# First expert layer of a four-stage model: rows scattered chunk by chunk to fixed expert regions, 31 unrolled tiles, results added to the residual in DRAM

## The chip, the cores and the metric

The kernel runs on one core of a Trainium2 chip. The metric is the device time of one execution in microseconds; the median of three runs of the kernel before is 4082.99 us (4080.82 to 4083.83). The profile is of one more execution. Numbers of the text are microseconds unless something else is said.

## The reference

The model takes `x` (4 sequences of 256 tokens in a state space form) and `txt` (4 sequences of 512 tokens of width 256), joins them to 4 x 768 = 3072 tokens, and passes them through five blocks: a state space block, a linear attention (delta) block, causal attention with an expert layer, a time-mixing block with an expert layer, and a last expert layer of 32 experts. The change is in the third block. After the attention it does:

```python
x = x + attn_out
nx2 = _layernorm(x, ln2_w, ln2_b)
gate_logits = nx @ gate_W                       # nx is nx2 here; 8 experts
topk_vals, topk_idx = jax.lax.top_k(gate_logits, 2)
gate_w = jax.nn.softmax(topk_vals, axis=-1)
for e in range(8):
    h = jax.nn.gelu(nx @ fc1_w[e].T + fc1_b[e])     # width 1024
    y = h @ fc2_w[e] + fc2_b[e]
    moe_out = moe_out + y * dense_gates[..., e:e + 1]
return x + moe_out
```

Every token thus goes to two of eight experts, and the residual gets its own sum, the attention's output, two weighted expert results and a bias that depends on the gates. All of it is fp32.

## The kernel before

The program is a list of stages on one core; each stage is one or more blocks, in which every engine has its own list of instructions, and ends in `round_end` (L52): the semaphores are cleared and all engines meet at a barrier. Where GpSimd has issued DMAs, `round_end(swdge=True)` also resets its DMA queue. The 3072 tokens lie in SBUF as 24 tiles of 128 rows (`g.h`, the residual; `NC = 6` chunks of `NB = 4` tiles). The third block, `layer0_ffn` (L2387), has these parts after the attention itself:

- `attn_finish` (L1090): loads constants in a block of its own, then runs a hardware loop of three rounds with two chunks each. A chunk is transposed on TensorE (L1128), multiplied by the output weights (L1136), added up and normalised on VectorE (L1185, `layernorm` L94, L1189, L1190), transposed again (L1143) and multiplied by the gate weights (L1148). ScalarE copies the transposes out of PSUM (L1159 to L1164), and GpSimd adds to the residual and keeps the normalised rows in `g.z` (L1169, L1173, L1175).
- `top2_gates` (L1199): for all 24 tiles at once, the top two (`pick_top`), the softmax of the two, and per chunk the bias term, by a product of the gates with the bias table (L1217, L1224), added to `g.h` (L1253).
- `top2_slots` (L1945): counts the tokens of every expert, works out a slot for each (token, expert) pair so that the experts follow each other in tiles of 256 rows, and then GpSimd scatters the rows to DRAM (`scr_slots`) with 48 indirect DMAs of 128 rows (L2027). The weights of the first four tiles are loaded meanwhile (L1973, L2101).
- `experts_gelu` (L2118): a block that loads the rows of eight tiles (L2106), then a hardware loop of four rounds with eight tiles each, 32 in all. TensorE transposes a tile (L2163), computes the first layer (L2176), and one tile later the second (L2188). ScalarE does the gelu out of PSUM (L2199); VectorE copies transposes and results (L2209, L2219); SP stores results to `scr_y_slots` and loads weights (2 MB a tile, four tiles ahead) and rows. Each round ends in a barrier.
- `top2_combine` (L2033): 48 indirect DMAs on GpSimd gather the two results of every token (L2050), and VectorE adds them, weighted, to `g.h` (L2064).

The last stage, `layer1_ffn`, is built differently, and its code is like that of the change: `route_and_scatter` ranks each chunk as it comes (L1565 to L1568), scatters it with indirect DMAs (L1646) while the next is at work, and stores pad rows behind each expert's rows (L1537); `sparse_experts` (L1742) is 224 unrolled tiles of 128 rows, whose results GpSimd adds to one of three tables in DRAM by an indirect DMA with an addition (L1893); `take_sums` (L1900) loads the tables and adds them to `g.h`.

## Time and profile before

| | us |
|---|---|
| median of three runs | 4082.99 |
| profiled execution, its own time | 4079.29 |
| its span (first to last instruction) | 4077.5 |
| TensorE busy | 2622.2 (64%) |
| VectorE busy | 1957.2 (48%) |
| GpSimd busy | 964.7 (24%) |
| ScalarE busy | 964.4 (24%) |
| mean granted TensorE clock | 0.771 of full |

The engines are PE (TensorE matmul), PEld (its weight loads), DVE (VectorE), ACT (ScalarE), POOL (GpSimd) and SP (SyncE, which issues DMAs). Busy shares are means over very different stages, so they don't say what bounds one of them. The granted clock is 0.5 (1.2 GHz) or 1.0 (2.4 GHz) at any moment; a number between is a mean. An fp32 matmul shows as two records. In the timeline a row stands for a run of like instructions, "x32" is how many, and the number in brackets is how long the engine sat idle before, and who released it.

### The profile page before, as it was taken

How to read it: one execution, taken by the hardware profiler on the slowest of the kernel's cores; microseconds unless marked ns; L12 is line 12 of the kernel's file. 1: busy time of each engine (PE TensorE's matmuls, PEld its weight loads, DVE VectorE, ACT ScalarE, POOL GpSimd, SP SyncE). 2: the span in 40 equal slices, each digit the busy share in tenths (PEclk: the TensorE clock that was granted, in tenths of full speed). 3: DMA queues.
4: the chain of work that ended last, by engine and by line, in shares of the span. 5: the costliest groups of instructions: out<-in, count | busy, mean ns of one | idle time of the engine just before them, and what ended most of it. 6: DMA issues, size and time to landing. Idle time of an engine off the chain costs nothing. (4 is left out here: it accounts for less than half of the span.)

```text
span 4077.5 us, 46344 instructions
## 1 busy us (share of the span) xinstructions
PE 2622.2 (64%) x13636; PEld 2029.1 (50%) x13636; DVE 1957.2 (48%) x5115; ACT 964.4 (24%) x2074; POOL 964.7 (24%) x824
## 2 busy tenths in 40 slices
PE   0368889883489976199997232230888536479993
PEld 0246677662245545188886122220777424257772
DVE  8456666667666644101011577770222245245554
ACT  0122221221346641022221111110222101034441
POOL 0011111110100012400001200004111347768883
PEclk9976665556779986599998555665999856789997
DMA  6010000001354400444445100007444573478887
GB/s 244 8 34 0 0 0 0 0 0 43 68 68 58 60 8 0 169 157 158 178 158 193 56 8 8 8 15 278 171 165 168 188 289 126 159 135 151 149 149 176
DMA packets 252354, 408.16 MB, mean 100 GB/s; under 512 B 73516, under 2 KB 200568, under 8 KB 238376
## 3 DMA queue, kind: packets, MB, share of 16 engines
q1 hardware_dynamic: 199976, 316.75, 25.4%
q0 software_dynamic: 52224, 89.56, 10.0%
q8 instruction: 71, 1.16, 0.1%
q14 instruction: 83, 0.68, 0.1%
HBM read 259.69 MB, written 146.23 MB: 100 GB/s over the span
## 5 line engine op out<-in xcount | busy, mean ns | idle before, releaser
L1893 POOL DMA_INDIRECT scr_acc<-me_y,me_ids x224 | 348.9, 1558 | 96.9 <-issue 52.0
L1053 DVE TENSOR_REDUCE ah_max<-banks 128x1 f32<-128x640 f32 (+4 forms) x224 | 208.1, 953 | 119.4 <-PE banks L942 119.1
L2176 PE MATMUL banks<-eg_xT,eg_w 128*128 128x256 f32 x1024 | 234.3, 388 | 6.8 <-DVE eg_xT L2209 3.5
L1793 PE MATMUL banks<-me_w_all,me_xT 128*128 x896 | 231.8, 381 | 0.3 <-issue 0.3
L2188 PE MATMUL banks<-eg_w,eg_hT 128*128 128x256 f32 x1024 | 225.6, 379 | 0.0
L1034 ACT ACTIVATE ah_probs<-banks 128x512 f32<-128x512 f32 x336 | 191.5, 596 | 131.6 <-PE banks L973 80.0
L2050 POOL DMA_INDIRECT l_tc_y<-scr_y_slots,l_pos x96 | 93.2, 971 | 545.9 <-PEq L2039 517.3
L2176 PEld LDWEIGHTS banks<-eg_xT,eg_w 128*128 128x128 f32 x1024 | 199.2, 195 | 37.3 <-issue 9.1
L1646 POOL DMA_INDIRECT scr_rows<-me_rows,rg_pos x192 | 184.8, 963 | 106.8 <-issue 61.7
L2188 PEld LDWEIGHTS banks<-eg_w,eg_hT 128*128 128x128 f32 x1024 | 192.7, 190 | 25.2
L2199 ACT ACTIVATE eg_hT<-banks,eg_w 128x256 f32<-128x256 f32 x256 | 121.2, 473 | 295.9 <-PE banks L2176 295.9
L488 PE MATMUL banks<-dn_vg,dn_masked 128*128 128x33 f32 x768 | 179.8, 402 | 0.0
L488 PEld LDWEIGHTS banks<-dn_vg,dn_masked 128*128 128x128 f32 x768 | 170.3, 328 | 14.4 <-issue 11.9
L1875 DVE COPY me_y<-banks 128x256 f32<-128x256 f32 x224 | 95.0, 424 | 166.0 <-DMA scr_acc<-me_y,me_ids 153.4
L623 DVE SCALAR_TENSOR_TENSOR dn_expo<-banks,dn_cum,dn_masks 128x128 f32<-128x128 f32 x384 | 108.0, 344 | 110.7 <-PE banks L467 110.5
L1793 PEld LDWEIGHTS banks<-me_w_all,me_xT 128*128 128x128 f32 x896 | 153.6, 191 | 12.4 <-issue 0.7
L2295 PE MATMUL banks<-ec_xk,ec_w 128*128 128x256 f32 x512 | 134.7, 423 | 25.7 <-DVE ec_xr L2361 12.8
L529 ACT ACTIVATE dn_decay<-dn_expo 128x512 f32<-128x512 f32 x96 | 60.5, 630 | 381.4 <-DVE dn_expo L623 381.4
L258 PE MATMUL banks<-ssm_fine,ssm_left 128*32 x512 | 37.8, 260 | 172.9 <-DVE ssm_left L250 172.9
L1809 PE MATMUL banks<-me_w_all,me_hT 128*128 x448 | 147.7, 411 | 0.8 <-DVE me_y L1875 0.6
L970 PE MATMUL banks<-ah_q,ah_k 99*128 99x256 bf16 (+3 forms) x672 | 134.6, 278 | 16.6 <-ACT ah_probs L1034 9.7
L2383 POOL TENSOR_TENSOR ec_k<-ec_relu 128x1024 f32<-128x1024 f32 x32 | 60.6, 1894 | 319.2 <-ACT ec_relu L2335 319.2
(528 smaller groups left out, 5637.9 us busy)
## 6 DMA issues: line engine op xcount, KB each, us to landing
ec_w<-in_m_w SPq DMA_DIRECT2D x36, 1282.0 KB, 6.1
eg_w<-in_m_w SPq DMA_DIRECT2D x36, 1028.0 KB, 5.1
eg_w<-in_m_w SPq DMA_DIRECT2D x36, 1024.0 KB, 7.1
me_x<-scr_rows SPq DMA_DIRECT2D x224, 146.0 KB
scr_slots<-ssm_zeros SPq DMA_DIRECT2D x5, 4096.0 KB
ec_x<-scr_slots SPq DMA_DIRECT2D x40, 512.0 KB, 6.5
me_w_all<-in_m_w SPq DMA_DIRECT2D x4, 3072.0 KB, 24.2
eg_x<-scr_slots SPq DMA_DIRECT2D x40, 256.0 KB, 6.9
```

The source lines that it names most:

```text
L488: mm = pe.matmul(ps[:, f, at:at + E1], Mb[:, n % 2, 2 * f + j, :], vg[:, b, 4 * f + r, :], start=True, stop=True)
L970: mm = pe.matmul(ps[:, 4 + n % 2, at:at + hi - lo], k6[:, G % 4, hh, kb * P:(kb + 1) * P], q6[:, G % 4, hh, lo:hi], start=True, stop=not diag)
L1034: act.activation(probs[:, p * 512:(p + 1) * 512], ps[:, 4 + step % 2, :], ACT.Exp).then_inc(e_done, 1)
L1053: dve.tensor_reduce(mx[:, G % 2, qc, heads[0]:heads[0] + k], src, AX_X, ALU.max).then_inc(pair_free[n % 2], 1)
L1646: pool.indirect_dma_start(g.scr_rows, at, t.rows[:, c * NB + b, :], None).then_inc(scattered, 16)
L1793: mm = pe.matmul(ps[:, 2 + i % 2, 0:2 * P], xT[:, i % 3, d], w, start=(d == 0), stop=(d == DC - 1))
L1809: pe.matmul(ps[:, 6 + i % 2, 0:D], hT[:, i % 2], w, start=True, stop=True).then_inc(y_psum, 1)
L1893: pool.indirect_dma_start(g.scr_acc[i % NACC], at, y[:, i % YRING], None, compute_op=ALU.add).then_inc(added[i % NACC], 16)
L2176: mm = pe.matmul(ps[:, k % 4, 0:TS], wA[:, i % AHEAD, d * F + f * P:d * F + (f + 1) * P], xT[:, i % 2, d, :], start=(d == 0), stop=(d == D ...
L2188: mm = pe.matmul(ps[:, 4 + h, 0:D], hT[:, (i - 1) % 2, f, h * P:(h + 1) * P], wB[:, (i - 1) % AHEAD, f * D:(f + 1) * D], start=(f == 0), s ...
L2199: act.activation(hT[:, i % 2, f, :], ps[:, (i * FC + f) % 4, 0:TS], ACT.Gelu, bias=wA[:, i % AHEAD, DC * F + f:DC * F + f + 1]).then_inc(h ...
L2295: mm = pe.matmul(ps[:, k % 2, 0:TS], w[:, i % AHEAD, at:at + P], xk[:, i % 2, d, :], start=(d == 0), stop=(d == DC - 1))
```

## The change

`layer0_ffn` no longer uses the slot tables, `top2_slots` and `top2_combine`. In their place:

- `attn_finish` and `top2_gates` become one unrolled block, pipelined over six chunks. For every chunk VectorE chooses the two experts, TensorE ranks the chunk's tokens against those seen so far (`rank_products`), and GpSimd scatters the rows, now with their gates and their token number behind them (268 floats), to the expert's own region of `scr_rows0`. Each expert's region has room for all tokens (`TT_CAP`), so a row's place is known as soon as its rank is. SP stores each finished chunk of the residual to `scr_h` in DRAM, and at the end pad rows behind each expert's last row. `tile_table`, at the end, works out for every tile its expert and first row (about 16 small operations, of which one product on TensorE, as in `route_and_scatter` before).
- `experts_gelu` is one unrolled block of 31 tiles (the most that can be needed). Its weights are first loaded in it. VectorE picks each row's gate and multiplies the result by it, and GpSimd adds the rows to `scr_h` by an indirect DMA with an addition, two per tile, where the next tile's wait for both of this one's.
- `sums_back` loads the residual back from DRAM.

The eight-expert layer of the fourth block keeps the old code. The diff, cut to its core (the removed functions stand above; the parts of `attn_finish` that are left out transpose, project, normalise and copy as before, with one buffer where there were two for the transposes):

```diff
+TT_CAP = SEQ * NB + 256
+TT_MAX = (2 * NC * NB * P + NE * (TS - 1)) // TS
...
+    def store_pads(self, sp, scr, pads_ready, sem):
+        sp.wait_ge(pads_ready, 1)
+        for e in range(NE + 1):
+            if e < NE:
+                at = sp.value_load(self.pad_row[0:1, e:e + 1], min_val=0, max_val=NE * TT_CAP)
+                dst = scr[bass.ds(at, TS)]
+            else:
+                dst = scr[NE * TT_CAP:NE * TT_CAP + TS]
+            sp.dma_start(dst.rearrange("(h p) n -> p h n", p=P), self.pad[:]).then_inc(sem, 16)
+        return NE + 1
...
+    def rank_products(self, pe, o, sel, n):
+        for b in range(n):
+            ob = o[:, b * NE:(b + 1) * NE]
+            pe.matmul(ob, self.tri[:, 0:P], sel[:, b], start=True, stop=False)
+            for k in range(b):
+                pe.matmul(ob, self.tri[:, P:2 * P], sel[:, k], start=False, stop=False)
+            mm = pe.matmul(ob, self.tri[:, P:2 * P], self.seen[:], start=False, stop=True)
+        return mm
...
+def attn_finish(nc, g, t):
...
+        NCONST = 16 * 8
+        out = ps[:, 2:4, :].rearrange("p k n -> p (k n)")
+        with nc.Block() as block:
+            @block.sync
+            def _(sp):
+                for dst, n in ((wo[:], "at_wo"), (gw[:], "m0_gate"), (rows[:], "af_rows"), (b2[:], "m0_b2")):
+                    sp.dma_start(dst, g.d[n]).then_inc(consts_loaded, 16)
+                t.load_consts(sp, g, consts_loaded)
+                for c in range(NC):
+                    sp.wait_ge(h_ready, c + 1)
+                    dst = g.scr_h[c * NB * P:(c + 1) * NB * P].rearrange("(b p) n -> p b n", p=P)
+                    sp.dma_start(dst, g.h[:, c]).then_inc(h_stored, 16)
+                n = t.store_pads(sp, g.scr_rows0, pads_ready, pads_stored)
+                sp.wait_ge(pads_stored, 16 * n)
+                sp.wait_ge(h_stored, 16 * NC)
...
+                def ranks(c):
+                    pe.wait_ge(sel_ready, c + 1)
+                    if c >= 1:
+                        pe.wait_ge(gT_ready, c)
+                    t.rank_products(pe, ps[:, 7, :], sel, NB).then_inc(rank_psum, 1)
+
+                def biases(c):
+                    pe.wait_ge(g_ready, c + 1)
+                    for b in range(NB):
+                        mm = pe.transpose(ps[0:NE, 7, b * P:(b + 1) * P], gt[:, b, :], g.ident[:])
+                    mm.then_inc(gT_psum, 1)
+                    pe.wait_ge(gT_ready, c + 1)
+                    if c >= 1:
+                        pe.wait_ge(h_ready, c)
+                    for b in range(NB):
+                        mm = pe.matmul(ps[:, 4 + b // 2, (b % 2) * D:(b % 2 + 1) * D], gT[:, b * P:(b + 1) * P], b2[:],
+                                       start=True, stop=True)
+                    mm.then_inc(bias_psum, 1)
...
+                for c in range(NC + 1):
+                    if c + 1 < NC:
+                        turn_a(c + 1)
+                        project(c + 1)
+                    if c < NC:
+                        turn_n(c)
+                        logits(c)
+                    if c >= 1:
+                        ranks(c - 1)
+                        biases(c - 1)
+                pe.matmul(ps[:, 6, 0:NE], t.tri[:, P:2 * P], t.seen[:], start=True, stop=True).then_inc(total_psum, 1)
+                pe.wait_ge(diag_ready, 1)
+                pe.matmul(ps[:, 0, 0:2 * P], t.tri[:, P:2 * P], t.diag[:].rearrange("p k n -> p (k n)"), start=True, stop=True
+                          ).then_inc(table_psum, 1)
...
+                for c in range(NC + 1):
+                    if c < NC:
+                        pool.wait_ge(x1_ready, 2 * (c + 1))
+                        pool.tensor_tensor(g.h[:, c], g.h[:, c], x1s[:, c % 2], ALU.add).then_inc(h_added, 1)
+                        if c + 2 < NC:
+                            start_x1(c + 2)
+                    if c >= 1:
+                        pool.wait_ge(placed, c)
+                        for b in range(NB):
+                            for k in range(2):
+                                n = (c - 1) * NB + b
+                                at = bass.IndirectOffsetOnAxis(pos[:, n, k:k + 1], axis=0)
+                                pool.indirect_dma_start(g.scr_rows0, at, t.rows[:, n, :], None).then_inc(scattered, 16)
+                pool.wait_ge(scattered, 16 * 2 * NB * NC)
...
+                def choose(c):
+                    dve.wait_ge(lg_psum, c + 1)
+                    dve.tensor_copy(lg[:].rearrange("p b e -> p (b e)"), ps[:, 6, 0:NB * NE]).then_inc(lg_read, 1)
+                    dve.wait_ge(lg_read, c + 1)
+                    if c >= 1:
+                        dve.wait_ge(rank_psum, c)
+                    pick_top(dve, link, lg[:], 2, v8[:], sel[:], eq[:], cum[:], cnt[:], ones[:])
+                    dve.engine_nop().then_inc(sel_ready, 1)
+                    if c >= 1:
+                        dve.wait_ge(gT_psum, c)
+                    dve.tensor_tensor(lg[:], lg[:], bc(v8[:, :, 0:1], [P, NB, NE]), ALU.subtract).then_inc(lg_ready, 1)
+                    link(dve.tensor_reduce(t.csum[:], sel[:].rearrange("p b e -> p e b"), AX_X, ALU.add))
+                    dve.wait_ge(rank_psum, c + 1)
+                    dve.tensor_tensor(t.seen[:], t.seen[:], t.csum[:], ALU.add)
+                    link(dve.tensor_tensor(rank[:], ps[:, 7, 0:NB * NE].rearrange("p (b e) -> p b e", b=NB),
+                                           bc(t.e_cap.unsqueeze(1), [P, NB, NE]), ALU.add))
+                    dve.wait_ge(e_ready, c + 1)
+                    link(dve.tensor_tensor(val[:], gt[:], sel[:], ALU.mult))
+                    link(dve.tensor_reduce(cnt[:], val[:], AX_X, ALU.add))
+                    link(dve.reciprocal(cnt[:], cnt[:]))
+                    link(dve.tensor_tensor(gt[:], val[:], bc(cnt[:].unsqueeze(2), [P, NB, NE]), ALU.mult))
+                    dve.engine_nop().then_inc(g_ready, 1)
+                    dve.tensor_copy(t.rows[:, c * NB:(c + 1) * NB, D:D + NE], gt[:])
+                    link(dve.tensor_tensor(val[:], rank[:], sel[:], ALU.mult))
+                    for b in range(NB):
+                        op = dve.max(posf[:, c % 2, b, :], val[:, b, :])
+                    link(op)
+                    dve.tensor_scalar(pos[:, c * NB:(c + 1) * NB, :], posf[:, c % 2, :, 0:2], -1.0, None, ALU.add).then_inc(placed, 1)
+
+                def add_biases(c):
+                    dve.wait_ge(bias_psum, c + 1)
+                    dve.wait_ge(h_added, c + 1)
+                    hc = g.h[:, c].rearrange("p b n -> p (b n)")
+                    dve.tensor_tensor(hc, hc, ps[:, 4:6, :].rearrange("p k n -> p (k n)"), ALU.add).then_inc(h_ready, 1)
...
+                for c in range(NC + 1):
+                    if c < NC:
+                        sums_and_norm(c)
+                    if c >= 1:
+                        choose(c - 1)
+                        if c >= 2:
+                            add_biases(c - 2)
+                add_biases(NC - 1)
+                tile_table(dve, link, t, (t.e_cap, t.at_tile, t.i_no), total_psum, diag_ready, table_psum, pads_ready,
+                           ps[:, 6, 0:NE], ps[:, 0, :], g.ident[:], TT_CAP)
+        s.round_end(swdge=True)
...
+def experts_gelu(nc, g, t):
...
+    XR, WR, NTL = 4, 4, TT_MAX
...
+                def load_rows(i):
+                    if i >= XR:
+                        sp.wait_ge(xT_psum, i - XR + 1)
+                        sp.wait_ge(w_ready, i - XR + 1)
+                    at = sp.value_load(t.row[0:1, i:i + 1], min_val=0, max_val=NE * TT_CAP)
+                    sp.dma_start(x[:, i % XR], g.scr_rows0[bass.ds(at, TS)].rearrange("(h p) n -> p h n", p=P)
+                                 ).then_inc(x_loaded[i % XR], 16)
+
+                def load_weights(i):
+                    if i >= WR:
+                        sp.wait_ge(y_psum, 2 * (i - WR + 1))
+                    e = sp.value_load(t.expert_no[0:1, i:i + 1], min_val=0, max_val=NE - 1)
+                    for w, n in ((wA, "m0_w1"), (wB, "m0_w2")):
+                        sp.dma_start(w[:, i % WR], g.d[n][bass.ds(e, 1)].rearrange("o p n -> p (o n)")
+                                     ).then_inc(w_loaded[i % WR], 16)
+                load_rows(0)
+                load_weights(0)
+                for i in range(1, XR):
+                    load_rows(i)
+                for i in range(1, NTL):
+                    load_weights(i)
+                    if i + XR - 1 < NTL:
+                        load_rows(i + XR - 1)
...
+                def weights(i):
+                    for h in range(2):
+                        op = dve.scalar_tensor_tensor(pick[:, i % 2, h], e_no[:], t.expert[:, i:i + 1], x[:, i % XR, h, D:D + NE],
+                                                      ALU.is_equal, ALU.mult)
+                    op.then_inc(picked, 1)
+                    if i >= 4:
+                        dve.wait_ge(added, 32 * (i - 3))
+                    dve.wait_ge(picked, i + 1)
+                    dve.tensor_copy(ids[:, i % 4], x[:, i % XR, :, D + NE].bitcast(I32))
+                    dve.tensor_reduce(wsel[:, i % 4], pick[:, i % 2], AX_X, ALU.add).then_inc(w_ready, 1)
+
+                def results(i):
+                    if i >= 2:
+                        dve.wait_ge(added, 32 * (i - 1))
+                    dve.wait_ge(w_ready, i + 1)
+                    for h in range(2):
+                        dve.wait_ge(y_psum, 2 * i + h + 1)
+                        dve.tensor_scalar(y[:, i % 2, h], ps[:, 4 + h, 0:D], wsel[:, i % 4, h:h + 1], None, ALU.mult
+                                          ).then_inc(y_ready, 1)
...
+            @block.gpsimd
+            def _(pool):
+                for i in range(NTL):
+                    if i >= 1:
+                        pool.wait_ge(added, 32 * i)
+                    for h in range(2):
+                        pool.wait_ge(y_ready, 2 * i + h + 1)
+                        at = bass.IndirectOffsetOnAxis(ids[:, i % 4, h:h + 1], axis=0)
+                        pool.indirect_dma_start(g.scr_h, at, y[:, i % 2, h], None, compute_op=ALU.add).then_inc(added, 16)
+                pool.wait_ge(added, 32 * NTL)
+        s.round_end(swdge=True)
+
+
+def sums_back(nc, g):
+    with Scope(nc) as s:
+        back = s.sem("sb_back")
+        with nc.Block() as block:
+            @block.sync
+            def _(sp):
+                for c in range(NC):
+                    src = g.scr_h[c * NB * P:(c + 1) * NB * P].rearrange("(b p) n -> p b n", p=P)
+                    sp.dma_start(g.h[:, c], src).then_inc(back, 16)
+                sp.wait_ge(back, 16 * NC)
+        s.round_end()
...
 def layer0_ffn(nc, g):
     with Scope(nc) as s:
-        g.gates0, g.sel0 = s.sb("gates0", [P, NC, NB, NE]), s.sb("sel0", [P, NC, NB, NE])
-        slot_tables(g, s, "l0_")
+        t = RoutedRows(s, "l0_", D)
         with Scope(nc) as n:
             g.z = n.sb("l0_z", [P, NC, NB, D])
-            with Scope(nc) as t:
-                g.v = t.sb("l0_v", [P, NC, NB, 16, 32])
+            with Scope(nc) as v:
+                g.v = v.sb("l0_v", [P, NC, NB, 16, 32])
                 attn_project(nc, g)
                 attn_heads(nc, g)
-                attn_finish(nc, g)
-            with Scope(nc) as w:
-                ld = TileLoads(g, w, "eg_", D, ("m0_w1", "m0_w2"))
-                top2_slots(nc, g, "l0_", g.sel0[:], g.gates0[:], lambda t: g.z[:, t // NB, t % NB, :], (), D, ld)
-                experts_gelu(nc, g, ld)
-                top2_combine(nc, g, "l0_", ld)
+                attn_finish(nc, g, t)
+        experts_gelu(nc, g, t)
+    sums_back(nc, g)
...
```

## Rows read from the trace of the kernel before

**Rows 1.** Busy time by stretch: us, busy us (instructions) of each engine, granted clock, DMA share, GB/s.
```profile
430.00:530.00 100.00, 82.17 (x340) 66.18 (x339) 67.42 (x191) 22.70 (x47) 17.79 (x24) 0.60 0.00 0
1491.40:1722.50 231.10, 93.64 (x364) 78.42 (x364) 80.91 (x283) 22.66 (x37) 80.58 (x66) 0.57 0.18 67
1722.50:2219.80 497.30, 468.07 (x2176) 408.02 (x2176) 49.92 (x100) 126.32 (x260) 0.00 (x0) 0.97 0.47 170
2219.80:2287.70 67.90, 0.00 (x0) 0.00 (x0) 20.07 (x48) 0.03 (x1) 46.60 (x48) 0.50 0.37 116
3380.00:3386.90 6.90, 6.28 (x29) 6.28 (x30) 2.17 (x9) 0.00 (x0) 5.07 (x7) 0.50 0.29 108
3586.00:4020.00 434.00, 405.86 (x2016) 308.04 (x2016) 244.68 (x1120) 195.04 (x672) 347.30 (x223) 0.99 0.87 146
```

**Rows 2.** Timeline, last of 48 scatters and first row load: start, us, engine, line.
```profile
1714.93 0.96 POOL L2027 DMA_INDIRECT scr_slots<-l_z,l_pos  x1 [0.30 <-issue]
1722.48 17.08 SPq L2106 DMA_DIRECT2D eg_x<-scr_slots  x10
```

**Rows 3.** Timeline of TensorE, first round of eight tiles and start of the second.
```profile
1729.35 9.16 PE L2176 MATMUL banks<-eg_xT,eg_w 128*128 128x256 f32 x32 [0.87 <-DVE eg_xT L2209]
...
1811.11 7.07 PE L2176 MATMUL banks<-eg_xT,eg_w 128*128 128x256 f32 x32
...
1825.36 7.07 PE L2176 MATMUL banks<-eg_xT,eg_w 128*128 128x256 f32 x32
1832.27 13.98 PE L2188 MATMUL banks<-eg_w,eg_hT 128*128 128x256 f32 x64
1850.65 1.11 PE L2163 MATMUL banks<-ident,eg_x 128*128 128x128 f32 x4 [4.41 <-PEq L64]
```

**Rows 4.** Timeline, the pieces of a chunk's work in attn_finish and top2_gates.
```profile
1503.08 7.89 PE L1136 MATMUL banks<-af_wo,af_aT 128*128 128x256 f32 x32
...
1508.01 1.41 DVE L98 BATCH_NORM_STATS2 af_stats<-af_x 128x6 f32<-128x256 f32 x4
...
1516.50 1.97 PE L1143 MATMUL banks<-ident,af_nx 128*128 128x128 f32 x8 [5.53 <-DVE af_nx L1190]
...
1519.65 3.59 PE L1148 MATMUL banks<-af_gw,af_nT 128*128 128x8 f32 x16 [1.17 <-ACT af_nT L1164]
...
1622.88 19.58 PE L1224 MATMUL banks<-af_b,tg_gT 8*128 8x256 f32 x48 [0.76 <-ACT tg_gT L1234]
1625.43 1.22 DVE L1253 TENSOR_TENSOR h_res<-h_res,banks 128x1024 f32<-128x1024 f32 x1 [7.21 <-PE banks L1224]
```

**Rows 5.** Timeline, last layer: a small VectorE step, pad stores, last scatter, next block.
```profile
3376.92 0.19 DVE L691 TENSOR_TENSOR rg_gsel<-rg_gsel,rg_geq 128x32 f32<-128x32 f32 x1
...
3530.74 37.08 SPq L1537 DMA_DIRECT2D scr_rows<-rg_pad  x30
...
3575.17 0.96 POOL L1646 DMA_INDIRECT scr_rows<-me_rows,rg_pos  x1 [0.30 <-issue]
...
3585.50 0.34 SPq L1764 DMA_DIRECT2D me_e_no<-in_m_marks  x1
3586.60 3.67 SPq L1770 DMA_DIRECT2D me_x<-scr_rows  x4
```

**Rows 6.** DMA issues: KB each, median us from issue to landing.
```profile
eg_w<-in_m_w SPq DMA_DIRECT2D x36, 1024.0 KB, 7.1
```

**Rows 7.** Line L1893: POOL idle before it for an earlier addition (us, times).
```profile
  DMA scr_acc<-me_y,me_ids: 3.2, 8
```

**Rows 8.** Line L2101 (weight loads): us from issue to landing.
```profile
DMA to landing us min/median/max: 4.7/6.2/23.4
```

**Rows 9.** Timeline, last layer: its last addition and the loads of the sums.
```profile
4020.39 1.55 POOL L1893 DMA_INDIRECT scr_acc<-me_y,me_ids  x1 [0.30 <-issue]
4032.28 22.16 SPq L1912 DMA_DIRECT2D mt_acc<-scr_acc  x18
4039.28 3.74 DVE L1922 TENSOR_TENSOR h_res<-h_res,mt_acc 128x1024 f32<-128x1024 f32 x3 [22.24 <-DMA mt_acc<-scr_acc]
```

521 lines of the change are left out of this document (266 added, 255 removed).

## The prediction

> **What bounds the kernel now.** The profiled execution took 4079.29, of which the span is 4077.5; the median of the runs shown is 4082.99, 3.7 more, and I add that 3.7 at the end. The change lies within one stretch of the span, so I read the busy time by stretch first and then the timeline at the stretch's edges. The third block, after its attention, has three parts [rows 1]: 231.1 us of attention output, gates and scatter (from 1491.4), 497.3 of expert tiles (from 1722.5) and 67.9 of gathers and weighted sums (from 2219.8, until the next stage starts at 2287.7). The reader is to see there that each has another limit. In the first no engine is busy for half of the time (PE 93.6, DVE 80.9, POOL 80.6 of 231.1) and the clock is 0.57: its steps run one after the other. The last 67 us of it are the 48 scatters alone, 1.26 apart, with the last issued at 1714.93 and the row loads at 1722.48 [rows 2]. In the second PE is the bound, 468.1 of 497.3 at clock 0.97. In the third PE is idle and DVE works 20 of 68: it goes at the pace of GpSimd's 48 gathers. Nothing of the next stage runs beside any of this, since a barrier ends each part, so what a part loses or gains is lost or gained by the whole.
>
> **Part A, chunks, ranks and scatter in one block (231.1 before).** I walk through the new block with the durations at the low clock and count from 1491.4.
> Start: eight constant loads in place of four, but no block of their own. I take first work at 7.6 after the start, and 6 to 9 as its ends.
> First chunk: transposes 2.0, copies 1.2 (the idle time before L1148), projection 4.0 (16 of the 32 records of L1136 in 7.89), one addition 0.7, normalisation 8.4 (1508.01 to 1516.45) [rows 4]: its rows are ready at 23.9. The second chunk's are ready 9.8 later (two additions and 8.4), at 33.7.
> Choice for a chunk: after DVE has normalised chunk c, PE must transpose it (2.0), wait for the copies (1.2) and make the logits (3.6) before, in its own order, it ranks chunk c-1 [rows 4]. A ranking of four tiles, 14 products, took 6.28 in the last layer (the stretch from 3380 [rows 1]). So the ranks are there 13.1 after the normalisation. DVE, whose choice is about 16 steps of 0.2 [rows 5], has waited some 9 us by then; the choice is hidden under PE, and if that cover went it would cost 3.4 per chunk. After the ranks DVE has about 2.3 (gates, products, places) and then the bias addition, 1.2 [rows 4]. Then it normalises the next, 9.8. Period: 13.1 + 2.3 + 1.2 + 9.8 = 26.4. PE's own work in a period is 2.0 + 4.0 + 2.0 + 3.6 + 6.3 + 0.7 + 3.3 (bias, 8 of the 48 records of L1224 in 19.58) = 21.9, with about 3.6 of copies that it waits for: 25.5, so PE and DVE are nearly tied. I take 26.0. POOL has two additions (4.7) and eight scatters (10.1, 1.26 each as in rows 2) in a period, 14.8, and is hidden: this is where 50 of the 60 us of scatters go.
> First choice: PE still has two projections before it, which I put at 1544.6 for its end; chunk 2 is normalised at 1554.4, chunk 5 three periods later, at 1632.4. Choice of chunk 4 to 1649; choice of chunk 5 with nothing before the ranks: 3.4 + 6.3 + 1.3, gates at 1660; biases 4.6 and addition 1.2: 1665.9.
> End: the totals and first table steps 1.9 later let SP store nine pads, 1.24 apart (30 in 37.08 [rows 5]): issued by 1679, landed and through the barrier at 1683.2. The rest of the table (7 us) and the last scatters (done by about 1671, and then the reset of the queue, which took 6.6 after the last issue in rows 2 and 9.4 in rows 5) lie beside it or a little short of it. The six stores of the residual are SP's and lie in the gaps, 5 of 6 beside the chunks. SP is also idle here otherwise.
> A: 191.8, that is 39.3 less. Its ends: the records above are at 1.2 GHz. A stretch in which PE was busy 82% still had clock 0.60 (the stretch from 430 [rows 1]), near what I expect here, so I take the low one. At 2.4 GHz throughout, the PE terms halve, the period is 20.5, and the part ends 28 us earlier. On the other side, handing over costs more than I see if steps that I took as ready are late; a period of 31 would add 20.
>
> Scatters now run beside VectorE's work. In the last layer they do too, and the 0.96 of one [rows 5] is the same as where VectorE is idle [rows 2], so I cost nothing for it; if each of the four scalings of a normalisation had to stand behind one scatter of 0.96, it would be 3.8 per chunk, 23 in all, and the time 3981. The Trainium skill, page "SBUF — State Buffer", section "Who interferes with whom", speaks for that: VectorE in a two-port mode and GpSimd lock each other out, whoever comes second, for a whole instruction. By that rule the sum would be 3981, by the rows 3958; it raises the chance of rival 2.
>
> **Part B, 31 unrolled tiles (497.3 before).** A tile takes 1825.36 - 1811.11 = 14.25 [rows 3]. From the first product (1729.35) to the end of the last (1846.25) eight tiles take 116.9, that is 8 x 14.25 + 2.9 for a cold start. One tile fewer: -14.25. Three rounds' ends fewer, each 4.4 idle, then transposes at the low clock, the wait for the first copy, and 2.1 of slow products: a round takes 123.3 (1727.4 to 1850.65 [rows 3]) against 8 x 14.25 = 114.0, so -9.3 each, -27.9. In the new block 31 x 14.25 + 2.9 = 444.7.
> Start: the weights of the first tile used to be loaded under the scatters; that cover is gone. SP issues the row load 1.1 after the block's first instruction [rows 5], the weights about 1.6 after that, and they land 7.1 later [rows 6]: first product at 9.8, against 6.9 before (1722.5 to 1729.35). The second tile's 2 MB have 10 us of the first tile to land in. I take 9.8; ends 8 and 17.
> Adding in DRAM: a tile has two additions. In the last layer GpSimd is held 1.55 by the issue of one [rows 9], and with three tables in turn, one issued every 1.86, it waited only 8 times of 224, 3.2 us in all, for the one three before [rows 7]; so an addition landed within about 4 us of its issue. Here the next tile waits for both: a cycle is 1.55 + 1.55 + 0.6 + landing, against 14.25, so a landing up to 10.5 is free. Behind the waiting instruction on POOL there is only the next addition; DVE waits for a y buffer of two tiles before. The additions meet the weights, 0.47 of the DMA engines' time, 6.7 per tile [rows 1]: if one stood behind all of them it would land after 10.7, just at the bound. So I cost them at nothing, with 0 to 6 as the ends. The gate product takes the place of a copy of the same size, and choice and ids of a tile are some 0.9 us on a DVE busy 49.9 of 497. The code is no longer in a loop: the 224 unrolled tiles of the last layer kept PE busy 405.9 of 434 us [rows 1], so I cost the fetching of it at nothing.
> End: the last result 0.4, its issue 1.9, and then until SP's next load as in rows 9 (4021.94 to 4032.28, 10.3): 12.6.
> B: 9.8 + 444.7 + 12.6 = 467.1, that is 30.2 less.
>
> The same 16 DMA engines carry both; the Trainium skill, page "DMA: Bandwidth & Descriptors", section "Issuing engines are not separate DMA queues", says that DMAs of several engines interleave there. By that rule an addition would not stand behind all of the weights, but land nearer to 4 than to 10.7; by the row alone it is the bound that I gave.
>
> **Part C, the residual back (67.9 before).** Six loads of 512 KB. In the last layer the first three of 18 had landed 7.0 after the first issue, and the rest were issued 1.23 apart [rows 9]; three more make 10.7. With the barrier (1.9) it is 12.6, or 55.3 less. Ends 10 and 17.
>
> **Sum.** -39.3 - 30.2 - 55.3 = -124.8; 4079.3 - 124.8 = 3954.5, and with the 3.7 of the median 3958.
>
> **The rivals.**
> (1) The clock in part A goes up, since PE works more densely than before. For it: 405.9 busy of 434 ran at 0.99; against it: 82 of 100 at 0.60 [rows 1]. It gives up to 28 less: 3930.
> (2) The chunks hand over worse than I think. PE ranks chunk c-1 behind the logits of chunk c, DVE waits for the ranks in the middle of its choice, and the only transposed buffer is single now, so each late step delays both. For it: 13.1 us of the period is such a chain; against: all its links are of known length. A period of 31 (+20 over the chunks) and 12 more before the first tile: +32, 3990. VectorE behind the scatters, +23, falls under it too.
> (3) The additions take 12 us to land: 15.7 per tile, +1.45 x 31 = 45, 4003.
> (4) Slower than before: the same mechanism, further on. One addition table instead of three, and GpSimd's wait for both additions of a tile before it issues the next, becomes the clock of part B. It takes back the whole gain when a tile costs 124.8 / 31 = 4.0 more, 18.3, which is a landing of 14.6. For it: weight loads took up to 23.4 to land when eight stood in a row [rows 8]; at 23.4 a tile is 27.1, +398, and the time 4356. Against: rows 7, and 10.7 is already the sum of everything that a tile moves.
>
> **How the numbers follow.** Forecast as summed: 0.62. Rival 1: 0.13. Rival 2: 0.14. Rival 3: 0.07. Rival 4: 0.03; 0.01 is for anything else, of the same size as no change. The forecast's own range, from the ends of the start, the pads, the drain and a period of 24.5 to 28, is 3942 to 3975. For 8 in 10 I take in half of rival 1 and most of rival 2: 3934 to 3988. This kernel's measurement can't tell a change under about 0.2% (8 us) from none. Rivals 1 to 3 are all well beyond it on the fast side: faster 0.96, same 0.01, slower 0.03.
>
> **What would show it.** Between the attention and the first expert product: about 201.6 (191.8 + 9.8), with scatters in groups of eight about 26 apart, DVE waiting some 9 us per chunk for the ranks, a clock near 0.6, and the pads last. In part B: PE tiles 14.25 apart throughout, no idle of 4.4, clock near 1.0, and POOL waiting for results rather than for its additions. In part C: six loads in about 12. I am wrong if tiles are further apart than 14.5, if DVE's idle time names the additions, if the last scatters rather than the pads end part A, or if PE waits for weights after the first tile.

## The result, and the profile after

The changed kernel takes 3947.84 (median of 4 runs, 3946.07 to 3949.62); the kernel before takes 4082.19 beside it (4 runs). The ratio is 0.9671, with a 95% interval of 0.9654 to 0.9687: 134 less. Predicted were 3958, and 3942 to 3975 as the forecast's own range. So the forecast case came true, 10 too high. The profiled execution took 3947.49.

Busy time by stretch of the kernel after, to be read beside the three middle rows of [rows 1] (us, busy of PE, PEld, DVE, ACT, POOL with instructions, granted clock, DMA share, GB/s):

```profile
1492.42:1678.84 186.42, 126.53 (x532) 103.53 (x532) 105.50 (x377) 23.46 (x42) 78.62 (x60) 0.60 0.22 72
1678.84:2143.38 464.54, 445.61 (x2108) 391.61 (x2108) 67.39 (x217) 118.70 (x249) 96.75 (x62) 0.98 0.58 177
2143.38:2155.42 12.04, 0.00 (x0) 0.00 (x0) 0.00 (x0) 0.00 (x0) 0.00 (x0) 0.50 0.85 261
```

| part | before | after | change | predicted |
|---|---|---|---|---|
| A, attention output to scatter | 231.1 | 186.4 | -44.7 | -39.3 |
| B, expert tiles | 497.3 | 464.5 | -32.8 | -30.2 |
| C, the residual complete | 67.9 | 12.0 | -55.9 | -55.3 |
| sum | 796.3 | 663.0 | -133.3 | -124.8 |

These three hold the whole difference: the profiled executions differ by 4079.29 - 3947.49 = 131.8, as the rest of the program took 1.5 longer. In part A GpSimd is busy for nearly the same time as before (78.6 against 80.6) and the part is 45 shorter: its work now lies beside TensorE's. In part C no compute engine works; the transfers move 261 GB/s.

The waits of VectorE and then of TensorE in part A after (us in total, times, longest):

```profile
DVE af_t_seen L2077 <- PE banks L1860: 42.6, 6, 9.3
DVE af_x L2058 <- PE banks L1922: 15.8, 2, 14.8
...
PE banks L1913 <- DMA af_t_rows<-in_m_ids: 9.5, 1, 9.5
PE banks L1932 <- DVE af_t_rows L2062: 8.7, 2, 5.3
```

The first row is the predicted wait for the ranks, in the middle of each choice (line 2077 is the first step behind it): "some 9 per chunk", measured 9.3 at most and 7.1 on average. The average is shorter because the choice itself took longer than planned (see the part on why). The third is the wait at the start for the last of eight constant loads.

Part B after: the timeline of TensorE at its start, between two tiles and at its end; GpSimd's last addition; SyncE's first loads of part C:

```profile
1682.88 1.12 PE L2173 MATMUL banks<-ident,eg_x 128*128 128x128 f32 x4 [15.08 <-DMA eg_x<-scr_rows]
1689.75 9.78 PE L2185 MATMUL banks<-eg_xT,eg_w 128*128 128x256 f32 x32 [5.76 <-DMA eg_w<-in_m_w]
...
2099.94 7.07 PE L2185 MATMUL banks<-eg_xT,eg_w 128*128 128x256 f32 x32
...
2114.19 7.07 PE L2185 MATMUL banks<-eg_xT,eg_w 128*128 128x256 f32 x32
2121.10 13.98 PE L2196 MATMUL banks<-eg_w,eg_hT 128*128 128x256 f32 x64
...
2135.87 1.56 POOL L2266 DMA_INDIRECT scr_h<-eg_y,eg_ids  x1 [0.57 <-DVE eg_y L2246]
...
2143.38 4.02 SPq L2279 DMA_DIRECT2D h_res<-scr_h  x6
```

Two tiles are 14.25 apart, as before [rows 3]; the idle of 4.41 between rounds has gone. The costliest lines of the page after, TensorE's first products and the additions (busy, mean ns of one | idle before, releaser):

```profile
L2185 PE MATMUL banks<-eg_xT,eg_w 128*128 128x256 f32 x992 | 221.9, 382 | 6.6 <-DMA eg_w<-in_m_w 5.8
...
L2266 POOL DMA_INDIRECT scr_h<-eg_y,eg_ids x62 | 96.7, 1560 | 373.3 <-DVE eg_y L2246 370.1
```

The idle time of 992 products is 6.6, and 5.8 of it is the one wait at the start; for no later tile does TensorE wait for weights. GpSimd waits 370.1 for results (line 2246). The view of line 2266 gives the landing of an addition:

```profile
DMA to landing us min/median/max: 3.7/3.9/9.7
```

### The profile page after: what moved, and what is told of

Its sections match the earlier page's. It is cut to its first block and busy times, and to the rows that moved or that the text cites. A ratio compares the mean times of both kernels' runs of the same rounds, so it can differ in the third digit from the quotient of the medians.

```text
span 3945.7 us, 46459 instructions
## 1 busy us (share of the span) xinstructions
PE 2633.2 (67%) x13736; PEld 2040.5 (52%) x13736; DVE 1980.3 (50%) x5278; ACT 957.4 (24%) x2068; POOL 1014.3 (26%) x832
## 5 line engine op out<-in xcount | busy, mean ns | idle before, releaser
L1725 POOL DMA_INDIRECT scr_acc<-me_y,me_ids x224 | 348.3, 1555 | 98.1 <-issue 52.2
L2185 PE MATMUL banks<-eg_xT,eg_w 128*128 128x256 f32 x992 | 221.9, 382 | 6.6 <-DMA eg_w<-in_m_w 5.8
L1478 POOL DMA_INDIRECT scr_rows<-me_rows,rg_pos x192 | 186.4, 971 | 106.5 <-issue 61.6
L2185 PEld LDWEIGHTS banks<-eg_xT,eg_w 128*128 128x128 f32 x992 | 190.4, 192 | 33.3 <-DMA eg_w<-in_m_w 6.2
L2196 PEld LDWEIGHTS banks<-eg_w,eg_hT 128*128 128x128 f32 x992 | 186.4, 190 | 23.9
L2266 POOL DMA_INDIRECT scr_h<-eg_y,eg_ids x62 | 96.7, 1560 | 373.3 <-DVE eg_y L2246 370.1
L488 PEld LDWEIGHTS banks<-dn_vg,dn_masked 128*128 128x128 f32 x768 | 170.3, 329 | 14.4 <-issue 11.8
L2527 PE MATMUL banks<-ec_xk,ec_w 128*128 128x256 f32 x512 | 134.2, 422 | 25.5 <-DVE ec_xr L2593 12.8
```

What stands on the lines that cost most here:

```text
L488: mm = pe.matmul(ps[:, f, at:at + E1], Mb[:, n % 2, 2 * f + j, :], vg[:, b, 4 * f + r, :], start=True, stop=True)
L1478: pool.indirect_dma_start(g.scr_rows, at, t.rows[:, c * NB + b, :], None).then_inc(scattered, 16)
L1725: pool.indirect_dma_start(g.scr_acc[i % NACC], at, y[:, i % YRING], None, compute_op=ALU.add).then_inc(added[i % NACC], 16)
L2185: mm = pe.matmul(ps[:, k % 4, 0:TS], wA[:, i % WR, d * F + f * P:d * F + (f + 1) * P], xT[:, i % 2, d, :], start=(d == 0), stop=(d == DC - 1))
L2196: mm = pe.matmul(ps[:, 4 + h, 0:D], hT[:, i % 2, f, h * P:(h + 1) * P], wB[:, i % WR, f * D:(f + 1) * D], start=(f == 0), stop=(f == FC - 1))
L2527: mm = pe.matmul(ps[:, k % 2, 0:TS], w[:, i % AHEAD, at:at + P], xk[:, i % 2, d, :], start=(d == 0), stop=(d == DC - 1))
```

## The experiments

Ten kernels were run. Each is compared by the lengths of its parts, and those with four or five runs also by their ratio to the kernel before. Part A took 186.4, 186.9 and 186.3 in the three kernels that have the same code for it, and part B 463.2 to 465.0 in the seven that have the same code for it. From the start of part C to the end of the program, where all are the same, it was 1798.8 to 1807.2. So the whole time of a single run says little about a few microseconds, and there the parts decide.

**The scatters alone put back behind the chunks.**

```
 for c in range(NC + 1):
     if c < NC: ... residual addition, next x1 ...
-    if c >= 1:
-        pool.wait_ge(placed, c); eight scatters of chunk c - 1
+for c in range(1, NC + 1):
+    pool.wait_ge(placed, c); eight scatters of chunk c - 1
```

> The chunk loop is kept, but GpSimd issues all 48 scatters behind it, as the kernel before did. Theory (40 of the scatters cost nothing where they are, and what they disturb is hidden under the wait for the ranks): chunk period stays 25.0; 48 scatters 1.26 apart from about 1658, ends at 1718, experts' block starts about 1725 instead of 1678.8: +46, time 3994. Rival (GpSimd's scatters hold VectorE up, as the 2.74 us of one 0.19 us step beside them suggests, and the chunks pay for it): the period falls to 22 or less, so that +46 shrinks to about +28, time 3976.

3959.86 (3957.48 to 3963.06), ratio 0.9698 (0.9682 to 0.9714): 12 more than the changed kernel, neither 46 nor 28. GpSimd's timeline in it, at the last additions and at both ends of the scatters:

```profile
1594.50 2.34 POOL L2036 TENSOR_TENSOR h_res<-h_res,af_x 128x1024 f32<-128x1024 f32 x1 [14.11 <-DVE af_x L2058]
1619.30 2.34 POOL L2036 TENSOR_TENSOR h_res<-h_res,af_x 128x1024 f32<-128x1024 f32 x1 [22.46 <-DVE af_x L2058]
1621.82 1.15 POOL L2045 DMA_INDIRECT scr_rows<-af_t_rows,af_pos  x1 [0.18 <-issue]
...
1682.10 0.96 POOL L2045 DMA_INDIRECT scr_rows<-af_t_rows,af_pos  x1 [0.30 <-issue]
```

My expectation had a wrong start in it. GpSimd's own loop ends with the last residual addition at 1621.6, not at the last placing at 1658, so four chunks' rows are ready and the 48 scatters run from there, 1.26 apart, under the rest of the chunks. They end at 1683 and the experts' block starts at 1690.16. Part A, which starts at 1490.67 here, takes 199.5, 13.1 more than after the change. The period, which the theory bore on, did not move: 25.0 on average between two waits for the ranks, against 24.8. But VectorE waited 52.5 for the ranks in place of 42.6:

```profile
DVE af_t_seen L2077 <- PE banks L1860: 52.5, 6, 10.3
```

The 10 are time that VectorE's steps no longer lose to GpSimd. Steps that stand beside GpSimd's additions are longer than alone by 18.3 in all after the change, and by 8.7 here. The scatters themselves lengthen a VectorE step by 0.23 at most (line 106, 0.64 in place of 0.41, once here). What they do after the change is to delay GpSimd's additions, which then fall into VectorE's choice. The wait for TensorE's ranks hides the difference. So it is worth 13 that scatters are issued as soon as a chunk is placed; the larger part of the gain needs only that they lie under the chunks somewhere.

**The tiles cut into rounds again.**

```
+for lo in range(0, NTL, 8):
+    hi = min(lo + 8, NTL)
     with nc.Block() as block: tiles lo to hi - 1, loads issued up to tile hi
```

> Part B alone undone in one respect: the 31 tiles stand in blocks of 8, 8, 8 and 7, each ended by its barrier, with the loads of the next block's first tiles issued ahead; nothing else is changed. Theory (a round's end cost 9.3: 4.4 idle, transposes, first copy, slow products): +28, time 3976, with three idle stretches of TensorE of 4 to 6 us between tiles 8, 16 and 24. Rival (much of the 9.3 was the loop itself and the clearing of its semaphores, which this version lacks): +10 to +15, time 3958 to 3963.

3988.32 (3982.85 to 3988.77), ratio 0.9767 (0.975 to 0.9783), 40 more than the changed kernel. In the profiled execution, the fastest of the four, part B takes 499.5 (1677.88 to 2177.34) against 464.5: three ends cost 34.9, 11.6 each, somewhat more than the 9.3 that I had read from [rows 3] and well above the rival's 10 to 15 in all. TensorE's waits:

```profile
PE banks L2177 <- PEq L2138: 19.6, 3, 6.6
```

Three idle times of 6.5, against 4.4 in the kernel before. Here GpSimd waits at each block's end for its additions to land, which the old rounds did not have; that would fit the 2.1 more, but I did not take it apart. The term of the sum (27.9 for three round ends) is confirmed in kind: such ends cost 11.6 each in this form of the block.

**Four additions for one.** The three extra ones go to tables that nobody reads.

```
 pool.indirect_dma_start(g.scr_h, at, y[:, i % 2, h], None, compute_op=ALU.add).then_inc(added, 16)
+for k in range(3):
+    pool.indirect_dma_start(g.scr_more[k], at, y[:, i % 2, h], None, compute_op=ALU.add).then_inc(added, 16)
```

> Each addition of a half tile into the residual is issued four times, the three extra ones into tables of their own which nobody reads; all are waited for. Theory (a cycle of part B is the larger of TensorE's 14.25 and GpSimd's issues plus a landing of 3.9): 8 x 1.56 + 0.6 + 3.9 = 17.0 per tile, +2.7 x 31 = +85, time about 4033, GpSimd waiting for its additions about 4 per tile. Rival A (additions stand behind the weights, so a landing is up to 10.7): 8 x 1.56 + 0.6 + 10.7 = 23.8 per tile, +295, time 4243. Rival B (something else than GpSimd's order holds the tiles): below +10.

One run of 4094.65: +147. Part B takes 606.6 against 464.5, +142. The tiles are 18.45 apart on average (from the first addition of the first tile, 1712.7, to the first addition of the last, 2266.2, over 30). GpSimd's timeline at the passage from one tile to the next, and, from the view of the extra additions' line, their landing:

```profile
1912.30 1.56 POOL L2268 DMA_INDIRECT scr_more<-eg_y,eg_ids  x1 [0.31 <-issue]
1916.78 1.56 POOL L2266 DMA_INDIRECT scr_h<-eg_y,eg_ids  x1 [2.92 <-DMA scr_more<-eg_y,eg_ids]
1918.64 1.56 POOL L2268 DMA_INDIRECT scr_more<-eg_y,eg_ids  x1 [0.30 <-issue]
```

```profile
DMA to landing us min/median/max: 3.6/5.2/10.1
```

The theory's form holds and its price was low: additions follow at 1.86 (1.56 and 0.30 between), not 1.56, so a cycle is 7 x 1.865 + 5.2 = 18.3. From the first tile's first addition to the last tile's it is 553.6, where the changed kernel takes 421.1 (1712.7 to 2133.8): 132.5 more. From there to part C it is 19.3 in place of 9.6, since the last tile has more to issue: together the 142. My expectation had left out that end as well. Rival A, all of them behind the weights, would give 23.8 and is out. With two additions the same form gives 1.9 + 3.9 = 5.8 against 14.25: the mechanism of rival 4 of the prediction was 8 us per tile away from setting the pace.

**Fewer rank products.** One product over the four tiles, the sums of earlier tiles by operands repeated over the later ones.

```
-for b in range(n): 1 product, b products of earlier tiles, 1 of `seen`   (14)
+pe.matmul(o[:, 0:n * NE], self.tri[:, 0:P], sel (all tiles), start=True, stop=False)
+for k in range(n - 1):
+    pe.matmul(o (tiles k + 1 to n - 1), self.tri[:, P:2 * P], bc(sel[:, k] ...), start=False, stop=False)
+pe.matmul(o (all tiles), self.tri[:, P:2 * P], bc(self.seen ...), start=False, stop=True)       (5)
```

> The ranks of a chunk are made with 5 products instead of 14 (one over all four tiles, the prefix sums by operands repeated over the later tiles); same result. Theory (the period of part A is the chain of TensorE from the normalised rows to the ranks, 13.1 in my sum, beside VectorE's work): the ranks fall from 6.3 to about 2.3 and the period from 25.0 to 21.0; five periods and the last choice give -24, time 3924, VectorE's wait for the ranks about 5.5 instead of 9.3. Rival A (the hand-over or GpSimd's port sets the period): -5 or less, time above 3943. Rival B (TensorE, less busy, stays at 1.2 GHz and its projections were the bound): period 21.5, hardly told apart, time 3927.

3925.71 (3924.71 to 3928.18), ratio 0.9612 (0.9596 to 0.9628): 22 less. Part A takes 165.5 (1491.16 to 1656.67), 20.9 less. The timeline of VectorE has the step behind the wait for the ranks in two successive chunks:

```profile
1580.34 0.17 DVE L2076 TENSOR_TENSOR af_t_seen<-af_t_seen,af_t_csum 128x8 f32<-128x8 f32 x1 [2.62 <-PE banks L1859]
1601.69 0.17 DVE L2076 TENSOR_TENSOR af_t_seen<-af_t_seen,af_t_csum 128x8 f32<-128x8 f32 x1 [3.82 <-PE banks L1859]
```

They are 21.35 apart; the average over the chunks is 21.4, against 24.8. What was taken from TensorE ahead of the ranks came off the period in full, so rival A (less than 5) is out. The time alone can't tell the theory from rival B, since TensorE's own order loses the same. The trace can: in these two periods VectorE had the normalised rows ready at 1570.51 and 1592.72, and TensorE began to transpose them at 1574.93 and 1596.28, 4.4 and 3.6 later, behind its projection of the next chunk. So TensorE's own order sets the period here, and not the chain from the normalised rows.

The next five stand on this kernel, with one run each. Four make one more change each, and the one in which VectorE adds the residual stands on the earlier turn.

**Pads over two queues** (five by SyncE, four by ScalarE).

> On top of the 5-product ranks (3925.7): the nine stores of the pad tiles are split over two queues, five issued by SyncE and four by ScalarE. Theory (the end of part A is the issue of nine pads, 1.17 apart): the last is issued after 5 x 1.17 instead of 9 x 1.17, and the next limit (the last scatter and the reset of GpSimd's queue) comes 1 to 2 us later, so part A ends 3 to 4 earlier: time about 3922. Rival (nine pads of 274 KB are a matter of the bytes, 261 GB/s as now, or the scatters already end it): part A ends where it did, within 1 us.

3921.42. Part A 163.5 in place of 165.5. SyncE's five pads take 6.98, where nine took 9.45: 1.65 apart in place of 1.13, and they land after 4.6 in the median in place of 2.6. So two queues slow each other. From SyncE's first pad to part B it is 11.8 in place of 13.2: the split gave 1.4 of the expected 3 to 4, and the rest of the 2.0 was there before the pads began. Pads did end part A.

**The turn of the attention output moved behind the ranks.**

```
+turn_a(1)
 for c in range(NC + 1):
     if c + 1 < NC:
-        turn_a(c + 1)
         project(c + 1)
     ... turn_n(c), logits(c), ranks(c - 1) ...
+    if c + 2 < NC: turn_a(c + 2)
     if c >= 1: biases(c - 1)
```

> On top of the 5-product ranks: TensorE turns the attention output of the chunk after next right behind the ranks, where it waits 1.37 for the gates, instead of behind the bias products, where the copies after it hold it for 1.17. Theory (the period of 21.35 is TensorE's own order): the period falls by 1.37 + 1.17 = 2.5 to 18.9, four periods, A 10 shorter, time about 3916. Rival (VectorE, 17 to 18 busy per period with what GpSimd's additions stretch, is already the bound): period above 20.5, A less than 4 shorter.

3924.39, part A 163.0: -2.5 and not -10. The period is 20.8 on average. TensorE now waits for the choice (0.56 in this chunk, 2.88 and 1.50 in the two before), and in the choice one step of 0.19 takes 2.75 while GpSimd adds:

```profile
1593.67 0.37 DVE L679 MAX8 af_v<-af_lg 128x8 f32<-128x8 f32 x4
1594.08 2.75 DVE L682 TENSOR_TENSOR af_eq<-af_lg,af_v 128x32 f32<-128x32 f32 x1
1596.75 0.18 DVE L683 TENSOR_TENSOR af_sel<-af_lg,af_v 128x32 f32<-128x32 f32 x1
...
1598.46 0.41 PE L1855 MATMUL banks<-af_sel,af_t_tri 128*128 128x32 f32 x2 [0.56 <-DVEq L2076]
```

The forecast of the rival held, a period above 20.5. VectorE isn't the only bound, since in all chunks but the first and last it still waits 1.7 to 3.9 for the ranks: the period now goes through both engines, VectorE's choice with what GpSimd stretches in it, and TensorE's ranks. That asks for the next kernel.

**The residual added by VectorE**, on top of the earlier turn: GpSimd's `tensor_tensor(g.h[:, c], g.h[:, c], x1s[:, c % 2], ALU.add)` is dropped and VectorE issues the same just ahead of its wait for the ranks.

> On top of the earlier turn (3924.4, where the period fell only from 21.3 to 20.7): VectorE, not GpSimd, adds the residual of a chunk, 1.2, in the time in which it waits for the ranks anyway. Theory (what holds the period is the choice of 16 small steps, one of which is held for 2.5 by GpSimd's addition of 2.35 beside it, so TensorE waits for it): the stretched steps (2.75 instead of 0.19) go, the period falls to 19 or less, A 7 shorter, time about 3917. Rival (VectorE's own work of 15 plus 1.2 is the bound, whoever adds): period 20.5 to 21.5, time 3924 or more.

3915.95, part A 157.0 (1494.09 to 1651.04), 6.0 less than with the turn alone. Line 682 with the addition on GpSimd (earlier turn), and with it on VectorE:

```profile
L682 DVE TENSOR_TENSOR af_eq<-af_lg,af_v 128x32 f32<-128x32 f32 x6 | 10.6, 1758 | 0.2
```

```profile
L682 DVE TENSOR_TENSOR af_eq<-af_lg,af_v 128x32 f32<-128x32 f32 x6 | 1.2, 192 | 0.2
```

And, in the timeline of the latter, the step behind the wait for the ranks:

```profile
1558.96 0.17 DVE L2085 TENSOR_TENSOR af_t_seen<-af_t_seen,af_t_csum 128x8 f32<-128x8 f32 x1 [2.77 <-PE banks L1859]
1578.03 0.17 DVE L2085 TENSOR_TENSOR af_t_seen<-af_t_seen,af_t_csum 128x8 f32<-128x8 f32 x1 [2.81 <-PE banks L1859]
```

The stretched steps are gone and the period is 19.1, the average too. VectorE does 1.2 more per chunk and the part is shorter: the lock, that is VectorE's step held until GpSimd's addition ends, was what held it, and not the amount of work.

**The first tile's weights loaded at the end of part A**, into the buffer of z.

> On top of the 5-product ranks: the weights of the first expert tile are loaded at the end of part A, into the buffer of z, which is no longer used then. Theory (first product 10.9 after the start of part B because it waits 5.8 for these weights): first product about 5.2 after the start, time 5.7 less, about 3920. Rival (the loads stand in one queue with the pads and end part A later, or the second tile's weights are late instead): less than 2 us in the time.

3925.81 in one run, no gain in the whole time; parts A and B together take 627.9 in place of 630.4. First product 9.2 after the start of part B (1655.95 to 1665.16) in place of 10.9: 1.7 of the 5.7. In place of the weights TensorE now waits for the rows: their transposes start 6.0 after the issue of the first row load (1657.07 to 1663.10), against 2.9 with the 5-product ranks alone, while 2 MB of weights, issued from 1653.48, land after 6.2 and 8.1.

```profile
1663.10 1.11 PE L2182 MATMUL banks<-ident,eg_x 128*128 128x128 f32 x4 [18.25 <-DMA eg_x<-scr_rows]
1665.16 9.63 PE L2197 MATMUL banks<-eg_xT,l_z 128*128 128x256 f32 x32 [0.95 <-DVE eg_xT L2239]
```

**Each constant waited for where it is used.**

```
-pe.wait_ge(consts_loaded, NCONST)
 turn_a(0)
+pe.wait_ge(wo_loaded, 16)
 project(0)
```

and likewise the row constants for GpSimd and VectorE, the rest ahead of the first logits.

> On top of the 5-product ranks: the eight constant loads at the start of part A are waited for where they are needed: TensorE starts its transposes at once and waits only for the projection's matrix, GpSimd and VectorE for the row constants. Theory (first work 8.3 after the start is the wait for the last of eight loads): the first chunk's projection starts 3 to 4 earlier and all of A with it, time about 3922. Rival (the first chunk is held by GpSimd's sum of 2.3 and VectorE's normalisation, or the second chunk's row takes it back): below 1.5.

3914.27, part A 158.1: -7.4, twice what I expected. (The whole time of this one run is 11.4 less; the other 4 lie outside part A.) The first transposes start 1.1 after the first load in place of 7.9, since they need none of the eight constants:

```profile
1492.52 1.34 PE L1915 MATMUL banks<-ident,af_a 128*128 128x128 f32 x8 [2.72 <-ACT af_a L1991]
1495.13 5.25 PE L1924 MATMUL banks<-af_wo,af_aT 128*128 128x256 f32 x12 [1.27 <-ACT af_aT L1999]
```

**All of them together.**

> All at once: 5-product ranks, constants waited for where needed, attention output turned earlier, residual added by VectorE, pads over two queues, first weights loaded at the end of part A. If they add up: 3925.7 - 7.4 (start) - 2.5 to -9.5 (turn and sum) - 2.0 (pads) - 1.7 (weights) = 3905 to 3912. Rival: the start's gain is partly the earlier clock, and pads and weights share a queue's end, so that only 10 of it remain: 3915.

3906.66 (5 runs, 3899.53 to 3909.27), ratio 0.9572 (0.9559 to 0.9585), in the range of the sum. Part A takes 151.1 (1492.10 to 1643.20) and part B 459.5, 14.4 and 5.3 less than with the 5-product ranks alone. The early weights give more here than alone: the first product comes 7.1 after the start of part B. This version is faster than the changed kernel too, by 41; the kernel before took 4079.52 beside it.

## Why the prediction came out 10 high

**Bounds of the kernel before, and the three parts as units:** right. Each part's change has the predicted sign and, to 5.4, 2.6 and 0.6, its size. Inside part A the step that gave the period was wrong, and its size came near by errors that cancel.

**Part A, start:** 7.6 predicted, 7.9 measured (1500.37). Right in size. I had not asked whether it could be nearly nothing.

**Part A, first chunks:** rows ready at 25.9 and 36.5 (GpSimd's release by VectorE at 1518.27 and 1528.95), predicted 23.9 and 33.7: 2 to 3 late. The first projection took 5.6 where I had put 4.0, and VectorE's line 103 took 0.58 and then 1.69 in place of 0.17. The first choice ended at 52.2, predicted 53.2.

**Part A, period:** 26.0 predicted, 24.8 to 25.2 measured (line 2077 at 1591.83, 1616.61 and 1641.85). The size is near, and the step behind it was wrong. I had found two candidates nearly tied, VectorE's chain over the ranks (26.4) and TensorE's own order (25.5), and had walked the first as the bound. The timeline of both engines in the middle of the part, and in the last period:

```profile
1577.18 6.29 PE L1922 MATMUL banks<-af_wo,af_aT 128*128 128x256 f32 x16 [1.17 <-ACT af_aT L1995]
1578.15 1.23 DVE L2062 TENSOR_TENSOR af_t_rows<-af_t_rows,af_rows 128x1024 f32<-128x1024 f32 x1
1583.30 1.04 PE L1932 MATMUL banks<-ident,af_t_rows 128*128 128x128 f32 x8
...
1627.76 1.22 DVE L2062 TENSOR_TENSOR af_t_rows<-af_t_rows,af_rows 128x1024 f32<-128x1024 f32 x1
1629.04 1.97 PE L1932 MATMUL banks<-ident,af_t_rows 128*128 128x128 f32 x8 [5.32 <-DVE af_t_rows L2062]
```

Line 2062 is the last step of the normalisation. Its rows are ready at 1579.38, and TensorE takes them 3.9 later (3.5 in the next period), straight from its projection (line 1922) and without idle time. So TensorE's own order is the bound there. It has 4.8 of short waits in a period of 24.8: for the copies behind each of two sets of transposes, for the gates, and for VectorE's bias addition. Only in the last period, where there is no projection left, does TensorE wait for the rows, and there the predicted chain is right: 12.9 from the rows to the ranks, predicted 13.1.

TensorE's order came near its 25.5 by misreadings that cancel. The projection's record in [rows 4] was not at 1.2 GHz, as I had taken it. The busy time of that stretch of the kernel before shows clock 0.89 (the third number from the end):

```profile
1503.08:1510.97 7.89, 7.89 (x33) 6.48 (x32) 4.48 (x15) 1.09 (x2) 2.35 (x1) 0.89 0.00 0
```

Half of it is my 4.0. At the high clock 32 records of this size take 7.07 [rows 3], half of which is 3.5. After the change the projection took 6.3 at clock 0.58 and 6.8 at 0.54. On the other side, the clock rose behind it: from 1583.30 to 1587.30 it was 1.00, and over the ranks 0.72. The transposes took 1.0 for 2.0, the logits 1.8 for 3.6 and the ranks 4.4 for 6.3, together 4.7 less. Against that stand 2.1 more for the projection (6.1 until the next step starts) and 1.9 more for the waits, the turning of the gates and the bias products: 25.5 - 4.7 + 4.0 = 24.8. That the period came within 5% is in part luck.

Over the part the clock was 0.60, between my two cases. Rival 1 (28 less, the high clock throughout) is out as a whole, but the high clock that it names is there in a part of each period.

**Part A, end:** pads last, as predicted (storing them over two queues moved the end by 1.4). The timeline of SyncE:

```profile
1665.85 9.44 SPq L1849 DMA_DIRECT2D scr_rows<-af_t_pad  x9
1678.84 0.37 SPq L2139 DMA_DIRECT2D eg_e_no<-in_tt_marks  x1
```

Of the 5.4 that part A is shorter than predicted, 3.0 was there when the pads began (173.4 after the start, predicted 187.6 less 11.2), of which the period is the larger part: chunk 5 was normalised at 136.6, predicted 141.0, 2.8 of that from three periods, and 1.4 was lost again on the way to the pads. 1.8 is the pads' pace, 9.44 for nine where [rows 5] had made it 11.2, and 0.6 what follows. The last scatter was issued at 1666.35.

**Scatters beside VectorE at nothing:** right in the time, wrong in the reason. I looked for a cost at the normalisation. There one scatter per period was itself held, 1.92 in place of 0.96, and VectorE's scalings were not. What held VectorE's steps were GpSimd's additions:

```profile
1521.27 1.69 DVE L103 TENSOR_SCALAR af_ltmp<-af_mv 128x4 f32<-128x4 f32 x1
...
1579.92 2.74 DVE L682 TENSOR_TENSOR af_eq<-af_lg,af_v 128x32 f32<-128x32 f32 x1
...
1582.90 2.46 DVE L686 TENSOR_TENSOR_SCAN af_cum<-af_ones,af_eq 128x8 f32<-128x8 f32 x4
...
1580.25 2.35 POOL L2036 TENSOR_TENSOR h_res<-h_res,af_x 128x1024 f32<-128x1024 f32 x1
1582.74 2.35 POOL L2028 TENSOR_TENSOR af_x<-l_z,af_rows 128x1024 f32<-128x1024 f32 x1
```

The first row is taken up below. In the second, a step that should take 0.19 ends with GpSimd's first addition (1582.6), and the four scans that should take 0.40 with its second. Both have two inputs in SBUF. In the other periods it was other steps. The groups of lines of VectorE over the part (busy, mean ns of one | idle before), where the mean of each alone is 161 to 192 ns:

```profile
L682 DVE TENSOR_TENSOR af_eq<-af_lg,af_v 128x32 f32<-128x32 f32 x6 | 10.5, 1754 | 0.2
L686 DVE TENSOR_TENSOR_SCAN af_cum<-af_ones,af_eq 128x8 f32<-128x8 f32 x24 | 4.5, 249 | 0.0
L688 DVE TENSOR_TENSOR af_cum<-af_cum,af_cnt 128x32 f32<-128x32 f32 x6 | 4.0, 672 | 0.2
L690 DVE TENSOR_TENSOR af_eq<-af_eq,af_cum 128x32 f32<-128x32 f32 x6 | 3.2, 532 | 0.2
L103 DVE TENSOR_SCALAR af_ltmp<-af_mv 128x4 f32<-128x4 f32 x6 | 3.0, 492 | 0.2
```

Over the part they are 18.3 longer than alone: 9.3, 2.1, 2.9 and 2.0 in the choice and 2.0 in line 103, a step of 0.17 in the normalisation that has a single input in SBUF. Its 1.69 in the second chunk ends at 1522.96, where GpSimd's addition ends at 1522.93. Of the 18.3, at most the 0.4 of line 103 in the first chunk is in the time, since TensorE waited for those rows. Behind the choice VectorE waits for the ranks, and TensorE took the second chunk's rows 4.2 after they were ready. I had priced the cover of the choice at "it would cost 3.4 per chunk" and not seen that it hid this too; where the cover was thinner, behind the earlier turn, the lock cost 6.

The Trainium skill, page "SBUF — State Buffer", section "Who interferes with whom", says that a VectorE instruction with two SBUF inputs contends with a GpSimd instruction that reads SBUF, one of them waiting for the other's whole instruction. By that rule, the trace agrees for the steps of the choice: the sizes are those of the additions of 2.35. The four scalings of a normalisation, on which I had laid it in the prediction, kept their mean of 0.41 beside the scatters.

**Part B, tiles:** 14.25 apart, and from the first product to the last 445.3 (1689.75 to 2135.08), predicted 444.7. The unrolled code has no cost that shows.

**Part B, start:** 10.9, predicted 9.8; the weights took 8 rather than 7 to land behind the row load (second issue at 1681.6, first product at 1689.75).

**Part B, additions at nothing:** right, with 14.25 against a cycle near 6. The landing of 3.9 in the median and 9.7 at most, beside transfers that take 0.58 of the DMA engines' time, puts out rivals 3 and 4, which needed 12 and 14.6. The Trainium skill, page "DMA: Bandwidth & Descriptors", section "Issuing engines are not separate DMA queues", has transfers of several engines interleave. By that rule an addition need not stand behind all of the weights, and the trace agrees.

**Part B, end:** a mis-sized term: 8.3 from the last product to part C, predicted 12.6. I took the 10.3 between the last addition and the next load from the last layer [rows 9]; here it is 5.9. In the other kernels run here it is 4.5 to 6.0. The last layer's number of additions (224) and of tables (three) doesn't explain its 10.3: with 248 additions to four tables, in the kernel with four for one, it was 4.7. The cause stays open.

**Part C:** 12.0, predicted 12.6.

**The 3.7 added at the end** was the wrong step of method: the median of the kernel before is 2.9 above its profiled execution, that of the kernel after 0.35. The offset is scatter between single executions; it doesn't carry over. It made 3.3 of the 10.

In sum: 3958 - 5.4 (A) - 2.6 (B) - 0.6 (C) = 3949.4, less 3.3 for the offset, and 1.5 that the rest of the span was longer: 3947.6.
